# First feed-forward stage of a four-layer decoder: two normalisations from one set of statistics, and loads, routing and scatter in one program with the shared expert

### Which function is being tuned?

```python
x = x + jnp.tanh(g_ffn[0]) * _L0_ffn_ref(_layernorm(x, axis=-1), L0_ffn_ln_w, L0_ffn_ln_b, ...)

def _L0_ffn_ref(hidden_states, ln_w, ln_b, router_w, gate_w, up_w, down_w, sh_gate, sh_up, sh_down):
    H = 256
    I = 512
    E = 8
    EPS = 1e-05

    def _layernorm(x, w, b):
        mu = jnp.mean(x, axis=-1, keepdims=True)
        var = jnp.mean(jnp.square(x - mu), axis=-1, keepdims=True)
        return (x - mu) * jax.lax.rsqrt(var + EPS) * w + b
    b, s, h = hidden_states.shape
    normed = _layernorm(hidden_states, ln_w, ln_b)
    xf = normed.reshape(-1, h)
    logits = xf @ router_w
    top_idx = jnp.argmax(logits, axis=-1)
    top_score = jax.nn.sigmoid(jnp.max(logits, axis=-1))

    def body(acc, ew):
        g, u, d, e = ew
        w = jnp.where(top_idx == e, top_score, 0.0)[:, None]
        xe = xf * w
        hmid = jax.nn.silu(xe @ g) * (xe @ u)
        return (acc + hmid @ d, None)
    routed, _ = jax.lax.scan(body, jnp.zeros_like(xf), (gate_w, up_w, down_w, jnp.arange(E)))
    shared = jax.nn.silu(xf @ sh_gate) * (xf @ sh_up) @ sh_down
    moe_out = (routed + shared).reshape(b, s, h)
    return hidden_states + moe_out

def _L1_xattn_ref(c, q, w_cq, b_cq, w_c, b_c, w_q, b_q, W_l, b_l):
```

### Which lines change?

The stage up to the scatter becomes one block. The two normalisations use one set of statistics: the mean and variance of X give the factor of the first, and for the second the variance is v(1+eps)+eps². ScalarE makes Z, the rows without weight and bias; TensorE turns Z over, and ScalarE applies the weight and bias, now one value for each partition, as it copies the turned tiles out. GpSimd applies them to Z's rows, and ScalarE later multiplies these by the score. ScalarE also makes X plus the gated first normalisation, as one scale and bias for each row. The logits are matmuls between the transposes. The placement (the same arithmetic, now in `find_places`) stands after the first quarter of the shared expert on VectorE, and the output matmuls of a quarter stand after the first gate unit of the next. All loads are issued by SyncE, small ones first. The cut diff:

```diff
+def find_places(dve, then, r, before_counts, totals, place, tile_expert, placed):
...
+        then(dve.tensor_tensor(r["carry"][:, t + 1, :], totals[:, t, :], r["carry"][:, t, :], ALU.add))
...
+    dve.tensor_copy(place, r["place_f"][:, :]).then_inc(placed, 1)
...
-            small = start_loads(c, "f0", [
-                (Sg[:, :, :], w["sh_gate"].rearrange("(k p) n -> p k n", p=P)),
-                (Su[:, :, :], w["sh_up"].rearrange("(k p) n -> p k n", p=P)),
-                (Sd[:, :, :], w["sh_down"].rearrange("(k p) n -> p k n", p=P)),
-                (router[:, :, :], w["router_w"].rearrange("(k p) n -> p k n", p=P)),
-                (lnw[:, :], w["ln_w"].partition_broadcast(P)), (lnb[:, :], w["ln_b"].partition_broadcast(P)),
-                (numbers[:, :, :], consts["numbers"])])
-            experts = start_loads(c, "f0_w", [
-                (dst[:, k, :, :], src[:, k * P:(k + 1) * P, :].rearrange("e p n -> p e n"))
-                for dst, src, n in ((Wg, w["gate_w"], DK), (Wu, w["up_w"], DK), (Wd, w["down_w"], nf))
-                for k in range(n)])
-            normalise(c, "f0_n1", c.X, c.XN)
-            finish_loads(c, small)
...
+                @block.sync
+                def _(sp):
+                    for dst, src in ((router[:, :, :], w["router_w"].rearrange("(k p) n -> p k n", p=P)),
+                                     (ln_cols[:, :, :], w["ln_cols"]),
+                                     (r["numbers"][:, :, :], consts["numbers"]),
+                                     (r["tiles_no"][:, :, :], consts["tile_numbers"]), (r["later"][:, :], consts["later"])):
+                        sp.dma_start(dst, src).then_inc(s["route_in"], 16)
+                    for dst, src in ((lnw, w["ln_w"]), (lnb, w["ln_b"])):
+                        sp.dma_start(dst[:, :], src.partition_broadcast(P)).then_inc(s["ln_in"], 16)
+                    for dst, src in ((Sg, w["sh_gate"]), (Su, w["sh_up"]), (Sd, w["sh_down"])):
+                        sp.dma_start(dst[:, :, :], src.rearrange("(k p) n -> p k n", p=P)).then_inc(s["shared_in"], 16)
+                    for dst, src, n in ((Wg, w["gate_w"], DK), (Wu, w["up_w"], DK), (Wd, w["down_w"], nf)):
+                        for k in range(n):
+                            sp.dma_start(dst[:, k, :, :], src[:, k * P:(k + 1) * P, :].rearrange("e p n -> p e n"))\
+                              .then_inc(s["experts_in"], 16)
+                    sp.wait_ge(s["experts_in"], 16 * (2 * DK + nf))
                 @block.vector
                 def _(dve):
                     def then(ins):
-                        dve.wait_ge(v.sem, v.mark(ins))
-                    then(dve.tensor_reduce(best[:, :], logits[:, :, :], X_AXIS, ALU.max))
-                    first_best(c, dve, then, logits[:, :, :], best[:, :], expert[:, :], eq[:, :, :], numbers[:, :, :])
+                        dve.wait_ge(steps.sem, steps.mark(ins))
+                    def gated(i):
+                        if i >= HID_RING:
+                            dve.wait_ge(s["out"], QT_B * ((i - HID_RING) // nf + 1))
+                        dve.wait_ge(s["silu"], i + 1)
+                        dve.tensor_tensor(hid[:, i % HID_RING, :], PS[:, 2 * (i % 2) + 1, :], silu[:, i % 2, :], ALU.mult)\
+                           .then_inc(s["hid"], 1)
+                    def add(t):
+                        dve.wait_ge(s["x_done"], t + 1)
+                        dve.wait_ge(s["out"], t + 1)
+                        add_scaled(dve, c, 4, c.X[:, t, :], PS[:, out_bank(t), 0:D]).then_inc(s["added"], 1)
+                    for t in range(NT):
+                        steps.mark(dve.bn_stats(stats[:, t, :], c.X[:, t, :]))
+                    for t in range(NT):
+                        dve.wait_ge(steps.sem, t + 1)
+                        steps.mark(dve.bn_aggr(mv[:, t, :], stats[:, t, :]))
+                    dve.wait_ge(steps.sem, steps.n)
+                    steps.mark(dve.tensor_scalar(roots[:, 0, :], mv[:, :, 1], EPS, None, ALU.add))
+                    at["var"] = steps.mark(dve.tensor_scalar(roots[:, 1, :], mv[:, :, 1], 1.0 + EPS, EPS * EPS, ALU.mult,
+                                                             ALU.add))
+                    dve.wait_ge(s["root"], 1)
+                    then(dve.reciprocal(roots[:, :, :], roots[:, :, :]))
+                    at["minus"] = steps.mark(dve.scalar_tensor_tensor(out=minus[:, 1, :], in0=mv[:, :, 0], scalar=-1.0,
+                                                                      in1=roots[:, 1, :], op0=ALU.mult, op1=ALU.mult))
+                    steps.mark(dve.tensor_scalar(kept_gain[:, :], roots[:, 0, :], c.tg[:, 4:5], 1.0, ALU.mult, ALU.add))
+                    then(dve.scalar_tensor_tensor(out=minus[:, 0, :], in0=mv[:, :, 0], scalar=-1.0, in1=roots[:, 0, :],
+                                                  op0=ALU.mult, op1=ALU.mult))
+                    at["gain"] = steps.mark(dve.tensor_scalar(minus[:, 0, :], minus[:, 0, :], c.tg[:, 4:5], None, ALU.mult))
+                    then(dve.memset(r["carry"][:, 0, :], 0.0))
+                    dve.wait_ge(s["route_in"], 80)
+                    dve.wait_ge(s["logits"], 1)
+                    then(dve.tensor_reduce(best[:, :], logits, X_AXIS, ALU.max))
+                    at["best"] = steps.n
+                    first_best(c, dve, then, logits, best[:, :], expert[:, :], eq[:, :, :], r["numbers"][:, :, :])
+                    dve.tensor_tensor(r["hot"][:, :, :], r["numbers"][:, :, :],
+                                      expert[:, :].unsqueeze(2).to_broadcast([P, NT, E]), ALU.is_equal)\
+                       .then_inc(s["hot"], 1)
+                    for n in range(B):
+                        for f in range(nf):
+                            gated(n * nf + f)
+                            if f == 0 and n >= 1:
+                                for t in range((n - 1) * QT_B, n * QT_B):
+                                    add(t)
+                        if n == 0:
+                            dve.wait_ge(s["counted"], 1)
+                            find_places(dve, then, r, before_counts, totals, place[:, :], tile_expert[:, :], s["placed"])
+                    for t in range((B - 1) * QT_B, NT):
+                        add(t)
                 @block.scalar
                 def _(act):
-                    act.wait_ge(v.sem, 1)
-                    act.activation(score[:, :], best[:, :], ACT.Sigmoid)
-            with nc.Block() as block:
-                @block.vector
-                def _(dve):
+                    act.wait_ge(steps.sem, at["var"])
+                    act.activation(roots[:, :, :], roots[:, :, :], ACT.Sqrt).then_inc(s["root"], 1)
+                    act.wait_ge(steps.sem, at["minus"])
+                    def turned_out(i):
+                        act.wait_ge(s["turned"], i + 1)
+                        for k in range(DK):
+                            last = act.activation(XNT[:, k, 2 * i * P:2 * (i + 1) * P],
+                                                  PS[:, i % 7, :].rearrange("p (k q) -> p k q", k=DK)[:, k, :], ACT.Identity,
+                                                  scale=ln_cols[:, 0, k:k + 1], bias=ln_cols[:, 1, k:k + 1])
+                        last.then_inc(s["xnt_out"], 1)
                     for t in range(NT):
-                        dve.tensor_scalar(c.XN[:, t, :], c.XN[:, t, :], score[:, t:t + 1], None, ALU.mult)
-            send = dispatch(c, "f0_d", place, tile_expert, expert[:, :], c.XN, consts, xs, send_later=True)
-            s = {k: c.sem("f0_" + k) for k in ("gate", "silu", "hid", "out", "added")}
-            with ExitStack() as sh:
-                silu, hid = c.sb(sh, "f0_silu", [P, 2, S]), c.sb(sh, "f0_hid", [P, nf, S])
-                with nc.Block() as block:
-                    @block.gpsimd
-                    def _(pool):
-                        send(pool)
-                    @block.tensor
-                    def _(pe):
-                        for n in range(B):
+                        act.activation(Z[:, t, :], c.X[:, t, :], ACT.Identity, scale=roots[:, 1, t:t + 1],
+                                       bias=minus[:, 1, t:t + 1]).then_inc(s["z_made"], 1)
+                        if t == 0:
+                            act.wait_ge(s["route_in"], 80)
+                        if t >= 3 and t % 2 == 1:
+                            turned_out((t - 3) // 2)
+                    turned_out(NT // 2 - 1)
+                    act.wait_ge(steps.sem, at["gain"])
+                    act.wait_ge(s["z_made"], NT)
+                    for t in range(NT):
+                        act.activation(c.X[:, t, :], c.X[:, t, :], ACT.Identity, scale=kept_gain[:, t:t + 1],
+                                       bias=minus[:, 0, t:t + 1]).then_inc(s["x_done"], 1)
+                    act.wait_ge(steps.sem, at["best"])
+                    act.activation(score[:, :], best[:, :], ACT.Sigmoid).then_inc(s["scored"], 1)
```

(200 more changed lines are left out.)

4 lines of the change are left out of this document (removed).

### What does the profiler show before the change?

The page is one execution under the profiler, slowest core; times in us unless marked ns, Lnnn a source line. Parts: engine busy times, 40 slices in busy tenths (PEclk is TensorE's granted clock), DMA queues, the critical chain, the costliest instruction groups (busy, mean ns, idle before and its releaser), DMA issues. The chain is left out here.

```text
span 2316.4 us, 28625 instructions
## 1 busy us (share of the span) xinstructions
PE 1754.9 (76%) x9439; PEld 1060.9 (46%) x9440; DVE 983.8 (42%) x3813; ACT 468.8 (20%) x942; POOL 290.5 (13%) x246
## 2 busy tenths in 40 slices
PE   7888049899288775888699999500799479998498
PEld 4455035455123555455444444400576345665265
DVE  4996352122321134154536664494223233653500
ACT  2011011011112001232224444100011032432210
POOL 2775001000200000000201110002000230000000
PEclk8899559999687787899759999755899788999799
DMA  8200700011300000000401100405333220000001
GB/s 217 67 1 1 250 14 27 19 41 38 134 0 0 1 33 0 1 1 1 126 1 42 38 1 1 148 0 177 109 112 113 75 73 1 2 2 2 37 0 36
DMA packets 72319, 112.58 MB, mean 49 GB/s; under 512 B 7557, under 2 KB 52708, under 8 KB 70212
## 3 DMA queue, kind: packets, MB, share of 16 engines
q1 hardware_dynamic: 52862, 75.89, 10.2%
q10 hardware_dynamic: 15238, 23.60, 3.1%
q0 software_dynamic: 4096, 11.54, 1.6%
HBM read 92.50 MB, written 18.50 MB: 48 GB/s over the span
## 5 line engine op out<-in xcount | busy, mean ns | idle before, releaser
L187 DVE SCALAR_TENSOR_TENSOR resid<-PS,tanh_gates,resid 128x256 f32<-128x256 f32 x96 | 46.4, 483 | 276.9 <-PE PS L2401 119.8
L1912 DVE CUSTOM_DVE_ANT_0 a_junk<-PS,a_masks 128x128 f32<-128x128 f32 (+3 forms) x256 | 115.8, 489 | 111.0 <-PE PS L1788 110.7
L1987 ACT ACTIVATE a_PT<-PS,a_pen_cols 128x512 f32<-128x512 f32 (+3 forms) x256 | 121.0, 524 | 154.7 <-PE PS L1805 154.7
L1788 PE MATMUL PS<-a_KS,a_QS 32*128 32x512 f32 (+3 forms) x512 | 140.9, 543 | 13.7 <-DVE a_neg_max L1912 11.8
L1802 PE MATMUL PS<-a_QS,a_KS 32*128 32x128 f32 (+3 forms) x512 | 116.2, 532 | 0.0
L615 DVE CUSTOM_DVE_ANT_0 a_products<-PS,a_near 128x128 f32<-128x128 f32 x512 | 110.5, 284 | 4.3 <-PE PS L794 4.1
L2229 DVE CUSTOM_DVE_ANT_0 a_junk<-PS,a_masks 128x144 f32<-128x144 f32 x256 | 68.8, 304 | 59.8 <-PE PS L2135 59.4
L1788 PEld LDWEIGHTS PS<-a_KS,a_QS 32*128 32x128 f32 x512 | 60.1, 206 | 73.8 <-DVE a_neg_max L1912 50.2
L2757 POOL DMA_INDIRECT f_c_got<-expert_out,f_place x32 | 31.2, 976 | 441.4 <-PEq L2753 432.3
L2658 PE MATMUL PS<-f_W,f_e_hidT 128*128 x368 | 83.3, 379 | 0.9 <-DVE f_e_hidT L2723 0.9
L2135 PE MATMUL PS<-a_KS,a_QS 32*128 32x144 f32 x512 | 80.8, 343 | 3.7 <-DVE a_neg_max L2229 2.9
(11 more groups left out here) (435 smaller groups left out, 3653.0 us busy)
## 6 DMA issues: line engine op xcount, KB each, us to landing
f_e_brow<-in_L_ffn_b_dram SPq DMA_DIRECT2D x23, 512.0 KB, 4.0
f_e_xr<-expert_in SPq DMA_DIRECT2D x46, 128.0 KB, 2.2
expert_out<-f_e_y SPq DMA_DIRECT2D x46, 128.0 KB, 1.7
a_KS<-in_ctx_key_slots_dram SPq DMA_DIRECT2D x4, 1024.0 KB, 7.2
a_VS<-in_ctx_value_slots_dram SPq DMA_DIRECT2D x4, 1024.0 KB, 10.8
f_W<-in_L_ffn_W_dram SPq DMA_DIRECT2D x4, 1024.0 KB, 15.7
f_W<-in_L_ffn_W_dram ACTq DMA_DIRECT2D x4, 1024.0 KB, 17.6
near_keys<-a_keys SPq DMA_DIRECT2D x12, 256.0 KB
```

The costliest lines, as they stand in the source:

```text
L1788: pe.matmul(PS[:, i % RING_A, 0:n], QS[r, g, b * S + qt * P:b * S + (qt + 1) * P], KS[r, b % 2, g, 0:n], start=True, stop=True).then_inc(s ...
L1912: dve.tensor_tensor_reduce(junk[:, i % 4, 0:n], PS[:, i % RING_A, 0:n], masks[:, b % 2, qt, 0:n], -1.0, 3e38, ALU.add, ALU.min, neg_max[:, ...
L1987: act.activation(PT[:, u % PT_RING, j, 0:width(kt)], PS[:, BANK_B + j, 0:width(kt)], ACT.Exp, bias=bias).then_inc(s["exped"], 1)
```

### How fast was the old version?

| | |
|---|---|
| median of 3 runs | 2335.55 us (2324.97 to 2336.89) |
| profiled execution, its time and span | 2318.16 us, 2316.4 us |
| TensorE busy, granted clock (share of full) | 1754.9 us (76%), 0.853 |
| VectorE, ScalarE, GpSimd busy | 983.8, 468.8, 290.5 us |
| TensorE busy in 268.5 to 302.7 us / clock | 0.00 us / 0.50 |
| in 302.7 to 321.3 | 17.21 us / 0.68 |
| in 321.3 to 340.4 | 1.22 us / 0.50 |
| in 340.4 to 358.9 | 17.00 us / 0.83 |
| in 358.9 to 430 | 66.84 us / 1.00 |
| in 430 to 500, the experts | 60.13 us / 0.95 |
| slots worked out on VectorE (L2481 to L2501) | 333.21 to 340.18 us |
| scatter (L2466), one issue after the other | 1.27 us apart |
| loads of both queues, 262 to 280 us | 343 to 391 GB/s |
| a table load of ScalarE | 1.28 us |
| GpSimd, one operation over 128x2048 (L871) | 3.63 us |

### What happened to the run time?

New time over old: 0.9665, so faster.

The changed kernel took 2248.73 us (median of 4, 2244.98 to 2266.18) against 2330.26 us before (median of 4, 2317.96 to 2336.89). The ratio is 0.9665, 95% interval 0.9604 to 0.9725. That is 81.5 us less by the medians, and 64 to 92 us by the interval.

The account below looks back on a forecast made before the run. Separately issued loads and a chain of small waiting steps were taken to bound the stage before the experts. Earlier statistics, interleaved logits and the shared expert bring the first fetch from 435 to 352, 83 us less: 2252 us, range 2236 to 2274.

Parts of the forecast that it names:

- The wait for the loads would go: Ahead of the statistics: loads leave beside them, so VectorE's 32.24 us idle time goes and they begin near 236.2.
- What the wait was: Ahead of the statistics: VectorE stood idle 32.24 us until the last load issue ended; only then did they begin, at 268.39.
- ScalarE makes 16 row tiles and 16 turned halves at 0.37 to 0.4 us each, 13.5 us: Between statistics and shared expert: ScalarE's work on normalised rows starts at 244.5 and takes some 13.5 us.
- ScalarE would set the pace there, with the logits hidden between: Rows and transposes: logits interleaved in ScalarE's 13.5 us instead of 11.42 us alone; the shared expert starts at 259.
- From the first shared matmul to the experts, 93 us: Shared expert, 259 to 352: units 55 us, slow start 3.5, output blocks 28, delays 2.5 and 1.5, tail 1.5.
- GpSimd and the scatter were hidden: Beside the shared expert: GpSimd's multiply and add and the scatter, 16 issues at 1.27 us, fit without adding time.
- The strongest way to the other side: Shared expert: TensorE's lower clock throughout doubles its 83 us, loads end some 10 us later; about 2345 us, slower 0.015.
- One queue would do for the loads: Loads: one queue at half of two queues' 380 GB/s ends 14 MB near 310, before they are needed.
- The sum: Whole stage: first expert fetch at 352 instead of 435, 83 us less, with experts and later stages unchanged.

### Why was the prediction right, and where its terms were off?

The main cause of the gain is that a serial stage of 198.9 us, from attention's last update of X to the first expert fetch, became one of 124.0 us. Three parts carry most of the 75.0 us:

- VectorE no longer waits for the issue of 14 MB of loads: 27.9 us. With the loads put back in blocks of their own the stage grew by 28.9 us.
- The second statistics are gone, with the pass and the block before them: 19.9 us. In the kernel before, one set of statistics alone shortened the stage by 13.2 us, since its pass over X, still on VectorE, then held a block's end.
- Routing no longer stands between the logits and the shared expert: 19.2 us. With routing put back ahead of the shared expert the stage grew by 12.1 us, so that much is the overlap; the other 7 us are mostly the shorter form of routing, 14.1 us alone where it took 19.2.

Smaller are rows, transposes and logits on three engines (4.3) and the output blocks laid between the gate units (4.1). Before, TensorE waited 1.41 us ahead of each of the four output blocks; after, it waited 1.48 us ahead of the last one only. No run undid these two by themselves, and the same code varies by 1 to 2 us there from trace to trace; with the logits put behind the transposes instead of between them the stage grew by 5.7 us.

The forecast was 2252 us, 83 us less than 2335.55. The changed kernel's median is 2248.73 us, within the range of 2236 to 2274, and 81.5 us below that of the kernel before. But the stage itself gave 75.0 us, not 83. That the whole came so close is luck: the other 6.5 us lie in the scatter between executions, not in the change.

- **The wait for the loads would go.** Right in kind: with the loads put back in blocks of their own the stage grew by 28.9 us, and the median lay 34 us higher. The prediction took 32.24 us of VectorE's idle time ahead of the statistics to be gone in full. The start of a block stays: VectorE still idled 4.34 us. So the term was 4.3 us too large.
- **What the wait was.** The prediction laid it to the last issue, and that holds. With only the four 1 MB loads of the down weights moved into the work's block, and the rest still ahead, the idle time fell from 33.1 to 10.2 us. In the kernel before, SyncE stood 23.75 us and ScalarE 16.16 us in those issues alone:

```profile
244.19 23.75 SPq L439 DMA_DIRECT2D f_Wd<-in_L_ffn_down_w_dram  x2
244.37 16.16 ACTq L439 DMA_DIRECT2D f_Wd<-in_L_ffn_down_w_dram  x2
```

  The block beside the loads has to be long enough: with the loads moved beside only the first normalisation of the old kernel, the block waited 23.17 us at its end, and the time did not change (ratio 0.9985, 0.9954 to 1.0016).
- **ScalarE makes 16 row tiles and 16 turned halves at 0.37 to 0.4 us each, 13.5 us.** This step failed. It took its price from a plain copy of 0.37 us out of PSUM. ScalarE's operation on 128x256 with scale and bias from memory took 0.595 us (0.558 where it reads PSUM), and 0.50 us from one to the next (16 in 7.96 us); with a scale alone 0.493 us, 16 in 6.48 (line, operation, count | busy us, mean ns | idle before):

```profile
L2935 ACT ACTIVATE f_Z<-resid,f_minus,f_roots 128x256 f32<-128x256 f32 x16 | 8.6, 595 | 0.6 <-DVE f_minus L2892 0.6
L2929 ACT ACTIVATE f_XNT<-PS,f_ln_cols 128x256 f32<-128x256 f32 x16 | 8.1, 558 | 3.6 <-PE PS L3000 3.5
L2958 ACT ACTIVATE f_Z<-f_Z,f_score 128x256 f32<-128x256 f32 x16 | 6.5, 493 | 0.0
```

  The Trainium skill, "ScalarE: Activation LUTs", What ACT_TABLE_LOAD costs, gives 186 ns plus 0.833 ns an element, 93 ns more for each operand that is a pointer, and a 93 ns overlap from one to the next. An estimate from these figures for 256 elements is 585 ns with two pointers and 492 with one. The trace agrees within 10 ns for the operations on SBUF (595 and 493); the one that reads PSUM, also with two pointers, took 558.
- **ScalarE would set the pace there, with the logits hidden between.** Also wrong. TensorE did, with transposes and logits of 2.45 us a pair of row tiles at the lower clock (a granted clock of 0.50); ScalarE waited 0.45 us of it. The stretch from the first rows to the first shared matmul took 21.6 us where 14.5 were forecast, 7.1 too few. With the logits taken out the pair fell to 1.89 us, and the logits alone then took 13.66.
- **From the first shared matmul to the experts, 93 us.** Measured 90.45. The stalls were smaller than forecast: the third gate unit waited 0.57 us, not 2.5, and the first output block 0.20 us, not the 1.5 forecast for placement and the score scalings. ScalarE had begun its pass over X at 273.97, 2.1 us before the first shared matmul at 276.08, which goes some way to explain the first; no run tests it. GpSimd and the scatter were hidden, as forecast. The strongest way to the other side, TensorE at its lower clock through the whole shared expert, did not come: the granted clock was 0.97 over these 90.45 us.
- **One queue would do for the loads.** Right in its conclusion, with a wrong rate. The loads were forecast to end near 310, at half the rate of two queues. One queue moved 386 GB/s from 254.5 to 276.1, where two had moved 343 to 391, and the traffic ended near 293. The Trainium skill, "DMA: Bandwidth & Descriptors", Issuing engines are not separate DMA queues, says that transfers of all issuing engines run on the same 16 DMA engines; by that rule a second queue adds no bandwidth, and the trace agrees.
- **The sum.** A block's start (4.3), the dearer rows and logits (7.1), less 0.7 for the small steps after the statistics and 2.5 in the shared expert, are the 8.2 us between 83 and 75. The next stage gave nothing back: from the first expert fetch to the first collection the three kernels with the old form of the stage took 157.7 to 157.9 us, four with the new form 157.4 to 158.7, and the profiled execution of the changed kernel 161.1, at a granted clock of 0.97 instead of 0.98. These 3 us are scatter as far as the other four traces show.

### What carries over to other kernels?

Look at how long a queue's sequencer stands in an issue, not only at where the data is needed: in a block that ends when all its programs do, large loads issued up front hold up everything behind them for as long as the issuing stands (here 27.5 us for 14 MB on two queues), and moved beside a short piece of work they do so at that piece's end. Give them to an engine with nothing else to do, in the block of the longest work. Count what one engine does in a row, price each operation by a row with the same operands, and ask which block a hidden piece of work really ends in. When a change acts on one stage of a long kernel, measure the stage in each trace, since the whole scatters more than the effect.

### What did the runs show of the hardware?

**TensorE kept its lower clock while it was busy.** In the changed kernel, transposes and logits (matmuls of 128x8) filled the engine, and the granted clock was 0.50, 1.2 GHz. It was still 0.50 in the first 4 us of the shared expert's matmuls of 128x512, and 0.96 in the 10 us behind them (windows: us, busy PE, PEld, DVE, ACT, POOL, clock, DMA share, GB/s):

```profile
255.00:265.00 10.00, 9.08 (x42) 8.50 (x43) 0.00 (x0) 9.21 (x20) 6.42 (x3) 0.50 1.05 386
265.00:276.00 11.00, 11.00 (x56) 11.00 (x54) 0.00 (x0) 8.21 (x18) 10.52 (x6) 0.50 1.04 386
276.00:280.00 4.00, 4.00 (x7) 1.91 (x7) 2.28 (x6) 4.00 (x10) 1.88 (x1) 0.50 1.05 378
280.00:290.00 10.00, 9.43 (x21) 3.87 (x20) 1.38 (x2) 6.02 (x10) 0.00 (x0) 0.96 1.10 348
```

In the kernel before, the clock was above the lower level in the transposes and the first logits, and 0.50 in the second half of the logits, with TensorE busy all through them:

```profile
302.70:309.80 7.10, 5.79 (x32) 4.71 (x32) 5.53 (x14) 4.54 (x8) 0.00 (x0) 0.79 0.00 0
309.80:315.00 5.20, 5.14 (x36) 5.17 (x36) 0.00 (x0) 0.00 (x0) 0.00 (x0) 0.76 0.02 5
315.00:321.30 6.30, 6.29 (x30) 6.19 (x30) 0.00 (x0) 0.00 (x0) 0.00 (x0) 0.50 0.00 0
```

The same 64 logit matmuls took 11.42 us there, and 13.66 to 13.79 us in two runs that had them at 0.50 throughout. What keeps the clock down here stays open.

**Identical code differs by up to 23 us from trace to trace.** Outside this stage the eight kernels are the same. Span less stage was 2117.5 us before and 2140.4 in the changed kernel's trace; in the six experiments it lay between 2117.7 and 2129.4. The last stretch of the program, from the last gather of the second collection on, shows it, first before, then after:

```profile
1844.60:2316.40 471.80, 397.31 (x2786) 249.25 (x2786) 172.14 (x773) 119.03 (x246) 33.41 (x39) 0.92 0.06 19
```

```profile
1784.90:2264.40 479.50, 405.36 (x2786) 253.07 (x2786) 172.42 (x773) 118.75 (x246) 33.44 (x39) 0.90 0.05 19
```

The same 2786 matmuls, 7.7 us longer at a granted clock of 0.90 instead of 0.92. The attention stage ahead of the change shows the same, 236.1 us at 0.93 and 242.6 at 0.91. Nothing in these runs ties that to the change: three of the changed kernel's four timed runs took 2244.98 to 2251.47 us and only the profiled one 2266.18. What decides the clock of an execution stays open.
